# Batch 0's normalisation on GpSimd, its value evictions on ScalarE, and the value weights' conversion on VectorE

### Which function is being tuned?

```python
def _layernorm(x, axis=-1, eps=1e-5):
    m = jnp.mean(x, axis=axis, keepdims=True)
    v = jnp.var(x, axis=axis, keepdims=True)
    return (x - m) / jnp.sqrt(v + eps)

# x: (16, 2048, 1024) f32, two batches per core; D = 1024, 16 heads of 64
xn = _layernorm(x)
# attention: q, k, v projections of xn, rotary q and k, causal softmax, Wo
q = xn @ Wq.T + bq
k = xn @ Wk.T + bk
v = xn @ Wv.T + bv
...
o = softmax(mask(rope(q) * scale @ rope(k).T)) @ v
attn = o @ Wo.T + bo
# experts: 8 dense expert products weighted by a thresholded gate
gate_logits = jax.nn.softmax(xn @ gate_w + gate_b, axis=-1)
weights = gate_logits * (gate_logits >= 0.1)
weights = weights / sum(weights)
ffn = sum_e weights[:, e:e + 1] * (xn @ expert_w[e] + expert_b[e])
out = x + attn + ffn
```

### What does the change do?

Six things change, all in batch 0's opening. GpSimd normalises the tiles, as subtract and multiply by the mean and the reciprocal deviation, in place of ScalarE, so VectorE no longer computes the shift. ScalarE evicts batch 0's first value groups, three steps behind its root, in place of VectorE. VectorE converts the four pieces of the value weights in place of GpSimd. The identity and the gate weights are loaded as f32 through SyncE's queue into the still empty second weight buffer, and GpSimd converts them. GpSimd's weight and constant loads are issued inside its normalising loop, after tiles 8 and 12. Batch 1 keeps its way, with one wait fewer on VectorE.

```diff
--- before.py
+++ after.py
@@ -209,6 +209,9 @@
 
         return R1[:, 4096 + c * 1024: 5120 + c * 1024]
 
+    wf = W[1][:, :].bitcast(F32)
+    idf, gwf = wf[:, 0:128], wf[:, 128:192]
+
     def x_tile(s, tt):
 
         if s == 0:
@@ -225,6 +228,8 @@
 
     s_id = sem("id")
     s_gw = sem("gw_")
+    s_if = sem("if")
+    s_gf = sem("gf")
     s_cb = sem("cb")
     s_cf = sem("cf")
     s_ms = sem("ms")
@@ -530,14 +535,14 @@
                                  qo[:, dc * L + tt * 128:dc * L + (tt + 1) * 128], idb[:, :])
             mm.then_inc(s_tq, 1)
 
-        t.wait_ge(s_id, 16)
+        t.wait_ge(s_id, 1)
         for s in range(BC):
             if s == 0:
                 for k in range(NT + LAG_V):
                     if k < NT:
                         transposes(0, k)
                     if k == LAG_V:
-                        t.wait_ge(s_gw, 16)
+                        t.wait_ge(s_gw, 1)
                     if k >= LAG_V:
                         t.wait_ge(s_xt, k - LAG_V + 1)
                         v_group(0, 0, k - LAG_V)
@@ -647,7 +652,6 @@
         def moments(s, tt):
             v.wait_ge(s_x[tt], 16 * (s + 1))
             if s > 0 and tt == 0:
-                v.wait_ge(s_nm, NT * s)
                 v.wait_ge(s_rs, NT * s)
                 v.wait_ge(s_xn, NT * s)
             stats_of(s, tt, 0)
@@ -656,15 +660,9 @@
             add_eps(s, tt)
             invert(s, tt)
 
-        def shift(s, tt):
-            v.wait_ge(s_rs, s * NT + tt + 1)
-            v.tensor_scalar(nmr[:, tt:tt + 1], mvar[:, tt * 2:tt * 2 + 1], rstd[:, tt:tt + 1], -1.0,
-                            op0=ALU.mult, op1=ALU.mult).then_inc(s_nm, 1)
-
-        def v_out(s, half, tt):
-            v.wait_ge(s_vp, s * 32 + half * NT + tt + 1)
-            v.tensor_copy(vh3[:, tt, half * 8:half * 8 + 8, 0:64],
-                          P[4 + tt % 2][:, :].rearrange("p (c e) -> p c e", e=64)).then_inc(s_ve, 1)
+        def piece(c):
+            v.wait_ge(s_wf[c], 16)
+            v.tensor_copy(Z[:, c * 1024:(c + 1) * 1024], wvf(c)).then_inc(s_cw, 1)
 
         def stat_max(h):
             tq = h // 8 % 2
@@ -725,20 +723,19 @@
         v.memset(aug[:, :], 1.0).then_inc(s_ms, 1)
         for s in range(BC):
             if s == 0:
-                for i in range(NT + LAG_V + 2):
-                    if i < NT:
-                        v.wait_ge(s_x[i], 16)
-                        if i >= 2:
-                            v.wait_ge(s_ag, i - 1)
-                        stats_of(0, i, 0)
-                        stats_of(0, i, 1).then_inc(s_bn, 1)
-                        mean_of(0, i)
-                        add_eps(0, i)
-                        invert(0, i)
-                    if i >= LAG_V + 2:
-                        v_out(0, 0, i - LAG_V - 2)
-                    if i < NT:
-                        shift(0, i)
+                for i in range(NT):
+                    v.wait_ge(s_x[i], 16)
+                    if i >= 2:
+                        v.wait_ge(s_ag, i - 1)
+                    stats_of(0, i, 0)
+                    stats_of(0, i, 1).then_inc(s_bn, 1)
+                    mean_of(0, i)
+                    add_eps(0, i)
+                    invert(0, i)
+                    if 1 <= i <= 3:
+                        piece(i - 1)
+                    if i == 3:
+                        piece(3)
                 v.wait_ge(s_cf, 16 * 4)
                 v.wait_ge(s_cb, 16 * 4)
             v.wait_ge(s_cs, 32 * (s + 1))
@@ -867,9 +864,8 @@
         def normalise(s, tt):
             n = s * NT + tt
             b = tt % 2
-            sc.wait_ge(s_nm, n + 1)
-            if n >= 2:
-                sc.wait_ge(s_tp, n - 1)
+            sc.wait_ge(s_nm, NT)
+            sc.wait_ge(s_tp, n - 1)
             sc.activation(XT[:, b * 1024:(b + 1) * 1024], x_tile(s, tt), AI,
                           bias=nmr[:, tt:tt + 1], scale=rstd[:, tt:tt + 1]).then_inc(s_xn, 1)
 
@@ -912,12 +908,13 @@
             if s == 0:
                 sc.wait_ge(s_ms, 1)
                 sc.activation(warm[:, :], one32[:, 0:1], AF.Sqrt)
-                for k in range(NT + 1):
+                for k in range(NT + 3):
                     if k < NT:
                         root(0, k)
-                        normalise(0, k)
-                    if k >= 1:
+                    if 1 <= k <= NT:
                         spread(0, k - 1)
+                    if k >= 3:
+                        v_out(0, 0, k - 3)
             for h in range(s * 16, s * 16 + 15):
                 square(h)
                 if h % 16 in (6, 7):
@@ -973,18 +970,25 @@
                 g.wait_ge(s_xn, NT * (s + 1))
             g.memset(vh3[:, :, :, 64:65], 1.0).then_inc(s_vo, 1)
 
-        g.dma_start(out=idb[:, :], in_=idn_d).then_inc(s_id, 16)
-        g.dma_start(out=gws[:, :], in_=gw_d).then_inc(s_gw, 16)
-        for c in range(4):
-            g.wait_ge(s_wf[c], 16)
-            g.tensor_copy(Z[:, c * 1024:(c + 1) * 1024], wvf(c)).then_inc(s_cw, 1)
-
-        g.wait_ge(s_xn, 9)
-        load(0, wqk_d[0])
-        g.wait_ge(s_xn, 13)
-        for dst, src in ((tri, tri_d), (e32, e32_d), (bvz, bvz_d), (ebx, ebx_d)):
-            g.dma_start(out=dst[:, :], in_=src).then_inc(s_cb, 16)
-        load(1, wqk_d[1])
+        g.wait_ge(s_if, 16)
+        g.tensor_copy(idb[:, :], idf).then_inc(s_id, 1)
+        for tt in range(NT):
+            g.wait_ge(s_rs, tt + 1)
+            if tt >= 2:
+                g.wait_ge(s_tp, tt - 1)
+            g.tensor_scalar(XT[:, tt % 2 * 1024:(tt % 2 + 1) * 1024], x_tile(0, tt), mvar[:, tt * 2:tt * 2 + 1],
+                            rstd[:, tt:tt + 1], op0=ALU.subtract, op1=ALU.mult).then_inc(s_xn, 1)
+            if tt == 1:
+                g.wait_ge(s_gf, 16)
+                g.tensor_copy(gws[:, :], gwf).then_inc(s_gw, 1)
+            if tt == 8:
+                load(0, wqk_d[0])
+            if tt == 12:
+                for dst, src in ((tri, tri_d), (e32, e32_d), (bvz, bvz_d), (ebx, ebx_d)):
+                    g.dma_start(out=dst[:, :], in_=src).then_inc(s_cb, 16)
+                g.wait_ge(s_gw, 1)
+                g.wait_ge(s_id, 1)
+                load(1, wqk_d[1])
         load_v(1)
         ones_beside(0)
         for s in range(BC):
@@ -1052,7 +1056,9 @@
             y.dma_start(out=wvf(c), in_=wv_d[0][:, c * 1024:(c + 1) * 1024]).then_inc(s_wf[c], 16)
 
         x_load(0, 0)
+        y.dma_start(out=idf, in_=idn_d).then_inc(s_if, 16)
         x_load(0, 1)
+        y.dma_start(out=gwf, in_=gw_d).then_inc(s_gf, 16)
         v_piece(0)
         x_load(0, 2)
         v_piece(1)

```

### Where does the old version spend its time?

The page is one execution under the profiler, slowest core; times in us unless marked ns, Lnnn a source line. Parts: engine busy times, 40 slices in busy tenths (PEclk is TensorE's granted clock), DMA queues, the critical chain, the costliest instruction groups (busy, mean ns, idle before and its releaser), DMA issues.

```text
span 1772.1 us, 39776 instructions; the slowest of 8 cores (1765.7 to 1772.1 us)
## 1 busy us (share of the span) xinstructions
PE 1701.2 (96%) x14937; PEld 959.7 (54%) x15186; DVE 800.9 (45%) x1618; ACT 849.5 (48%) x882; POOL 195.9 (11%) x191
## 2 busy tenths in 40 slices
PE   5999999999999999999999999999999999999999
PEld 3433466666666665445444444666666666554444
DVE  6677443443444443643216782333333343334433
ACT  5332477777777762104311324777777777430000
POOL 1466200000000000000005660000000000000000
PEclk9999999999999999999999999999999999999999
DMA  9645601111116214153623544111111261312133
GB/s 279 113 86 117 166 6 41 38 38 34 33 41 197 71 29 119 25 95 85 178 103 100 120 92 135 26 26 26 26 26 26 68 173 26 107 37 48 33 92 137
DMA packets 53988, 142.51 MB, mean 80 GB/s; under 512 B 9520, under 2 KB 9776, under 8 KB 47280
## 3 DMA queue, kind: packets, MB, share of 16 engines
q1 hardware_dynamic: 46176, 90.28, 16.3%
q0 software_dynamic: 7632, 49.69, 16.0%
HBM read 147.68 MB, written 25.17 MB: 98 GB/s over the span
## 4 chain that ended last, share of the span: by engine, by line
PE 78%; issue 7%; ACT 7%; DVE 3%; DMA 2%; SPq 2%; POOL 1%; DVEq 0%; ACTq 0%; POOLq 0%
PE PA L396 25%; PE PA L386 24%; PE PB L507 9%; ACT s_Z L944 7%; PE PS L340 5%; PE PS L562 5%; PE PA L562 4%; PE PS L414 4%; SPq L1080 1%; DMA s_kT<-s_R 1%; DVE s_st L631 1%; DMA s_kT<-x 1%; PE PS L529 1%; PE PA L381 1%; PE PB L362 1%
## 5 line engine op out<-in xcount | busy, mean ns | idle before, releaser
L944 ACT ACTIVATE s_Z<-PS,s_negm 128x1024 bf16<-128x1024 f32 (+1 forms) x588 | 590.0, 1033 | 235.0 <-PE PS L414 228.3
L692 DVE SCALAR_TENSOR_TENSOR s_R<-PA,s_wcol,s_R 128x512 f32<-128x512 f32 x512 | 369.6, 748 | 713.8 <-PE PA L396 522.7
L396 PE MATMUL PA<-s_w,s_xnT 64*128 64x512 bf16 x4802 | 670.4, 376 | 6.1 <-DVE s_R L692 3.0
L396 PEld LDWEIGHTS PA<-s_w,s_xnT 64*128 64x128 bf16 (+1 forms) x4960 | 353.9, 93 | 246.3 <-issue 116.5
L386 PE MATMUL PA<-s_w,s_xnT 128*128 128x512 bf16 x1500 | 337.0, 379 | 3.9 <-DVE s_R L692 1.6
L414 PE MATMUL PS<-s_qo,s_kT 64*128 64x512 bf16 (+3 forms) x1280 | 293.3, 344 | 0.0
L386 PEld LDWEIGHTS PA<-s_w,s_xnT 128*128 128x128 bf16 x1536 | 147.8, 98 | 175.1 <-issue 5.5
L507 PE MATMUL PB<-s_vh,s_Z 128*128 128x65 bf16 x4036 | 148.2, 193 | 20.3 <-ACT s_Z L944 17.8
L963 POOL DMA_DIRECT2D s_w<-wex x36 | 19.2, 533 | 1286.3 <-PE PA L396 920.9
L507 PEld LDWEIGHTS PB<-s_vh,s_Z 128*128 128x128 bf16 x4036 | 141.4, 97 | 15.9 <-issue 0.9
L901 ACT ACTIVATE s_XS<-s_R 128x1024 bf16<-128x1024 bf16 x32 | 33.8, 1056 | 213.2 <-POOL s_R L1004 213.2
(11 more groups left out here) (99 smaller groups left out, 961.6 us busy)
## 6 DMA issues: line engine op xcount, KB each, us to landing
s_w<-wex POOLq DMA_DIRECT2D x36, 1024.0 KB, 9.0
s_R<-x SPq DMA_DIRECT2D x64, 256.0 KB, 5.7
s_kT<-x SPq DMA_DIRECT2D x16, 512.0 KB, 4.8
s_w<-wqk POOLq DMA_DIRECT2D x8, 1024.0 KB, 10.4
s_kT<-s_R SPq DMA_DIRECT2D x128, 64.0 KB, 2.0
s_qo<-s_R SPq DMA_DIRECT2D x128, 64.0 KB, 2.4
part<-s_R SPq DMA_DIRECT2D x32, 256.0 KB, 3.7
s_kT<-part SPq DMA_DIRECT2D x32, 256.0 KB, 6.6
```

The lines of the kernel that those rows point to most:

```text
L396: return t.matmul(P[tt % 2][:, 0:512], xnT[lo:lo + n, fc * L + tt * 128: fc * L + (tt + 1) * 128], W[load_no(s, "ex", p // 8, p % 8) % 2][ ...
L692: v.scalar_tensor_tensor(a, bank[:, 0:512], wcol[:, tt * 8 + e: tt * 8 + e + 1], a, op0=ALU.mult, op1=ALU.add).then_inc(s_ac, 1)
L944: sc.activation(pt_head(m, h).rearrange("p (k c) -> p k c", k=2)[:, :, off:512], PS[:, h * 1024:(h + 1) * 1024].rearrange("p (k c) -> p k ...
```

### How long did it take before?

| what | value |
|---|---|
| median of 3 runs | 1774.49 us (1773.44 to 1797.45) |
| the profiled execution's own time | 1774.01 us |
| its span on the slowest core | 1772.1 us (all cores 1765.7 to 1772.1) |
| TensorE busy | 1701.2 us (96%) |
| VectorE busy | 800.9 us (45%) |
| ScalarE busy | 849.5 us (48%) |
| GpSimd busy | 195.9 us (11%) |
| granted TensorE clock, all cores | 1.0 |

### What did the forecast say?

The prediction took TensorE, busy 96% of the span, as the bound, so only the opening, paced by VectorE's chain, could pay. Savings of 0.7 + 4.8, about 5.5 us, led to 1769.5 us, 80% between 1765.5 and 1774.

### Faster or slower?

Slower: a run takes 1.1% more time than it did.

| | before | after |
|---|---|---|
| median | 1773.65 us (20 runs) | 1795.21 us (20 runs) |
| ratio to before, 95% interval | | 1.0112 (1.0097 to 1.0126) |
| span of the profiled execution, slowest core | 1772.1 us | 1791.5 us |
| query and key stage begins, slowest core | 64.07 us | 83.73 us |

Some executions of either kernel had one die at a lower clock and took longer; they are in the medians and not in the ratio, which is why the medians differ by more, 21.6 us. The ratio's 0.0112 of 1773.65 us is 19.9 us, and the query and key stage begins 19.7 us later. On cores 0 to 3 it began at 63.08, 64.78, 63.00 and 64.90 us before, and at 82.94, 85.79, 82.91 and 84.05 us after, 20.0 us later in the mean (19.7 us over all eight cores). So all of the loss lies in the opening, and what follows keeps its pace.

What follows compares the result with a forecast made beforehand.

Steps and rivals of the forecast that it cites:

- What bounds the opening: Batch 0's opening: VectorE's chain sets 2.79 us a tile before; TensorE, at about 2.4 us, becomes the limit after.
- Taking eviction and shift off VectorE, and normalisation off ScalarE: Opening: VectorE loses 0.69 and 0.20 us, leaving about 2.15 a tile; ScalarE swaps 1.24 for a 0.60 us eviction.
- GpSimd's normalisation at 1.1 to 1.3 us a tile: Opening, GpSimd: duration estimated from its 1.04 us conversion of the same 1024 columns, half hidden by two buffers.
- The rival, a slower GpSimd with its DMA issues on top: Opening: GpSimd at 2.54 us a tile plus six 0.55 us issues, stage ends some 2 us later, 1776 us; no chance given.
- DMA issues inside GpSimd's loop: Opening, GpSimd's normalising loop: six issues of 0.55 us each, counted only on the slower side, not in the forecast's sum.
- ScalarE's order, with the root behind a value eviction: Opening, ScalarE: work of 0.19, 1.01 and 0.60 us, about 2.1 us with gaps; no term for the root waiting.
- The gain of 5.5 us from TensorE as the new limit: Opening: tile 4's transposes start 0.7 us earlier, then eleven tiles at 2.4 us, 26.4 instead of 31.2 us, save 4.8.
- Everything behind the opening shifts as a whole: After the opening: everything starts about 5.5 us earlier, weights load earlier too, and TensorE keeps its pace.

### Why was the prediction wrong?

The forecast was 1769.5 us, and the kernel took 1795.21 us. The main cause: GpSimd's subtract and multiply of a 128x1024 f32 tile with a bf16 result takes 3.8 us, and the 16 tiles in a row set the pace of the opening. With that instruction replaced by a plain conversion of 1.04 us and nothing else touched, the kernel took 1770.41 us instead of 1795.21; with the normalisation given back to ScalarE, and shift and evictions to VectorE, it took 1774.57 us, level with the 1774.16 us of the kernel before.

- **What bounds the opening: right.** The forecast put the limit before at VectorE's chain of 2.79 us a tile, and TensorE's own need at 2.38 us. With the plain conversion on GpSimd TensorE ran at 2.37 us a tile.
- **Taking eviction and shift off VectorE, and normalisation off ScalarE: right.** In the kernel after VectorE has finished all statistics by 48 us and is idle until the query and key stage, and one tile's statistics follow the last tile's after 2.13 us, where 2.15 were forecast; ScalarE's group of value evictions shows 0.60 us each.
- **GpSimd's normalisation at 1.1 to 1.3 us a tile: this is the step that failed.** It was estimated from the conversion, 1.04 us for the same columns, as if two operations with one input went at the speed of a copy. They took 3.92 us in the first eight tiles and 3.78 us in the last eight. VectorE's own work explains little of it: beside an idle VectorE a tile still took 3.77 us. Two buffers hide latency but not a rate: between tiles 4 and 15 a tile took 3.77 us against 2.84 us before, which is 10.3 us; tile 4 began 1.6 us later, tile 15 took 2.5 us longer than on ScalarE, DMA issues in GpSimd's loop took 3.5 us and waits for the root 1.9 us. Together that is, but for rounding, the 19.7 us by which the next stage began later. The Trainium skill, GPSIMD Engine Reference, 4.1 Engine selection, says of GpSimd that "1-input is roughly line-rate". The conversion's 1.04 us for 1024 columns agrees; the one-input subtract and multiply, 3.78 us, does not, and the measurement decides.
- **The rival, a slower GpSimd with its DMA issues on top: right in kind, short in size.** It priced GpSimd at 2.54 us a tile, double the two-input row of 1.27 us for 512 columns, and gave 1776 us. Its own terms do not add up to the 2 us of loss that it named: eleven tiles at 2.54 us and six issues of 0.55 us are 31.2 us, just what these tiles took before. The two-input add turned out to be the cheaper form: the one-input subtract and multiply is 1.5 times its price per column. The rival was given as the strongest way to the other side but bounded nothing, since no row of the same form stood behind it.
- **DMA issues inside GpSimd's loop: seen only in the rival, and undercounted in the sum.** The forecast's sum gave them nothing. They cost 1.1 us with the fast conversion (tile 13 after 3.49 us instead of 2.37) and 3.5 us in the kernel after, where no buffer is ahead to cover them.
- **ScalarE's order, with the root behind a value eviction: not in the forecast's sum.** With the fast conversion TensorE ran at its own pace in spite of it. In the kernel after it cost 1.9 us behind tile 4. With one operation of 2.86 us in place of the two, the kernel took 1784.67 us in its one run, 10.5 us more than before, and 5.2 us of its opening behind tile 4 were such waits. So the duration of GpSimd's instruction is the main cause, and the order adds to it once GpSimd sets the pace.
- **The gain of 5.5 us from TensorE as the new limit: even with the fast conversion about a third of it was missing.** With the fast conversion the query and key stage began 4.3 us earlier on the slowest core (59.78 against 64.07 us), and also in the mean of all eight, and the median fell by 3.8 us. The DMA issues took 1.1 us, and tile 4's transposes began at 26.3 us instead of 25.9, since its data came at 22.4 us instead of 22.1.
- **Everything behind the opening shifts as a whole: right.** The stage began 19.7 us later and the span grew by 19.4 us.

What it is in GpSimd's instruction that costs is in part open. Constants in place of the values per partition took 3.65 us, one operation in place of two 2.86 us; why one operation is still 2.7 times a conversion was not tried further, nor were other types of the result.

### What carries over to other kernels?

Price an instruction that moves to GpSimd by a row of the same form, operation and count of operations, and not by a conversion of the same size: here they differ by a factor of 3.6. If no row has that form, the price of the unknown carries the whole forecast, so state at which duration the sign turns and give the slower side its chance. Here that is not the pace of a tile before: from the start of tile 4's normalisation to the end of tile 15's it was 32.4 us, and twelve tiles on GpSimd with 3.5 us of DMA issues fill that at 2.4 us a tile, an estimate from these rows without any wait; at 2.86 us the kernel lost 10.5 us. A move that takes work off a busy engine pays only if the engine that gets it stays under the new limit, with its DMA issues and its waits for the other engines counted in.

### What did the runs show of the hardware that was not expected?

- **GpSimd's tensor_scalar, 128x1024 f32 to bf16:** 3.78 us for two operations with values per partition, 3.65 us with constants, 2.86 us for one operation; a conversion of the same shape took 1.04 us.
- **GpSimd's tile and VectorE's conversion were mostly longer side by side; beside the statistics GpSimd's tile was not.** In the kernel after GpSimd's first four tiles, beside VectorE's conversion of the weights, took 7.97 and 8.25 us a pair, the next two beside statistics alone 7.54 us, the same 3.77 us a tile as beside an idle VectorE. VectorE's conversion of 1024 columns took 0.92 us in the mean beside the busy GpSimd (1.03, 1.11, 0.69 and 0.86) and 0.69 us when ScalarE normalised. It was not so every time. The third of these four, and one at 13.04 us in the kernel whose subtract and multiply took constants, took 0.69 us with GpSimd in the middle of a tile. What decides it stays open. The two groups:

```profile
L665 DVE CAST s_Z<-s_R 128x1024 bf16<-128x1024 f32 x4 | 3.7, 923 | 2.8 <-DMA s_R<-wv 2.8
```

```profile
L676 DVE CAST s_Z<-s_R 128x1024 bf16<-128x1024 f32 x4 | 2.8, 688 | 1.3 <-DMA s_R<-wv 1.2
```

  (the first of the kernel after, the second of the one with ScalarE normalising; after the bar stand the busy time in us and the mean ns of one).
- **Behind long waits TensorE also ran at a slower clock.** In 4 us windows of the kernel after (busy time of PE, PEld, DVE, ACT, POOL, then the granted clock, DMA share and GB/s):

```profile
28.00:32.00 4.00, 1.47 (x21) 1.00 (x19) 3.47 (x10) 1.23 (x3) 4.00 (x2) 1.00 0.97 325
32.00:36.00 4.00, 3.64 (x25) 2.06 (x23) 3.36 (x11) 1.57 (x4) 3.28 (x2) 0.57 1.01 332
...
64.00:68.00 4.00, 0.81 (x11) 0.45 (x9) 0.00 (x0) 0.71 (x3) 4.00 (x3) 1.00 0.76 79
68.00:72.00 4.00, 3.21 (x16) 1.58 (x17) 0.00 (x0) 1.02 (x1) 4.00 (x2) 0.71 1.08 155
```

  After stretches in which it was busy for 1.47 and 0.81 us of 4, the mean granted clock was 0.57 and 0.71, so part of each window ran at the lower level, 1.2 GHz, and the value group at 69.24 us took 3.21 us instead of 1.89. These 1.3 us reached GpSimd, by way of the eviction and the root, as its wait of 1.18 us. They are a small part of the 20 us and came behind the waits: in the kernel that only multiplies, a value group at 60.45 us, before which TensorE had waited 3.02 us for a tile, took 3.62 us, and GpSimd's next wait was 2.88 us; with the fast conversion the clock of core 2 was 1.00 in every 10 us of the opening.
